# Embedding stage: one mean and variance for two normalizations, norm weight and bias moved into the attention's weights

**Profile.** One profiled execution on the slowest core, in us unless ns is written; L12 is line 12 of the kernel. 1 busy time (PEld: TensorE's weight loads), 2 busy tenths in 40 slices (PEclk: granted clock), 3 DMA queues, 4 the chain that ended last, 5 costly groups with the idle time before them and its releaser, 6 DMA issues. The chain is left out here.

```text
span 2180.7 us, 71723 instructions
## 1 busy us (share of the span) xinstructions
PE 1782.9 (82%) x29315; PEld 1129.2 (52%) x29316; DVE 1330.5 (61%) x2918; ACT 1155.9 (53%) x2338; POOL 1002.4 (46%) x707
## 2 busy tenths in 40 slices
PE   5557777610989999149999999999999999999967
PEld 4435555410778888025555555555555555555545
DVE  7958787750544554665565555555555555556568
ACT  3337776320544543246666666666666666666444
POOL 4510000145000000647777777777777777777521
PEclk9969999755999999569999999999999999999989
DMA  3251000113222221320000000000000000000001
GB/s 115 82 236 63 0 0 0 45 41 125 102 92 82 82 82 44 112 67 3 26 22 8 27 3 27 3 27 27 3 27 3 27 27 3 27 3 3 3 14 47
DMA packets 41111, 94.30 MB, mean 43 GB/s; under 512 B 5980, under 2 KB 23648, under 8 KB 38818
## 3 DMA queue, kind: packets, MB, share of 16 engines
q1 hardware_dynamic: 35700, 77.45, 10.3%
q0 software_dynamic: 4736, 12.85, 1.9%
q10 hardware_dynamic: 432, 0.39, 0.1%
HBM read 58.76 MB, written 31.92 MB: 42 GB/s over the span
## 5 line engine op out<-in xcount | busy, mean ns | idle before, releaser
L1671 PE MATMUL ps_kv<-layer_w_pair,pair 128*128 128x512 f16 x2304 | 562.0, 380 | 1.7 <-issue 1.7
L1497 POOL TENSOR_TENSOR kv_pair<-kv,kv_pair 128x1024 f16<-128x1024 f32 x192 | 409.8, 2134 | 293.0 <-ACT kv_pair L1538 292.9
L1600 DVE SCALAR_TENSOR_TENSOR kv<-ps_kv,kv_b 128x512 f32<-128x512 f32 x384 | 265.0, 690 | 350.4 <-PE ps_kv L1671 348.9
L1671 PEld LDWEIGHTS ps_kv<-layer_w_pair,pair 128*128 128x128 f16 x2304 | 209.7, 98 | 221.5 <-issue 4.5
L1538 ACT ACTIVATE kv_pair<-kv 128x1024 f16<-128x1024 f32 x192 | 201.1, 1047 | 137.1 <-DVE kv L1600 137.0
L130 PE MATMUL ps_q_or_x<-pair,layer_w_pair 128*128 128x392 f16 x1152 | 213.4, 334 | 7.2 <-PEq L1195 7.2
L1508 POOL TENSOR_TENSOR outer_pair<-outer,outer_pair 128x1024 f16<-128x1024 f32 x96 | 204.5, 2130 | 14.3 <-ACT outer_pair L1568 13.7
L130 PE MATMUL ps_q_or_x<-y_pair,layer_w_pair 128*128 128x392 f16 x1152 | 208.1, 331 | 1.2 <-DVE state L1627 1.2
L1545 ACT ACTIVATE state<-state,proj_b 128x392 f32<-128x392 f32 x176 | 99.8, 614 | 162.1 <-DVE state L1627 162.1
L130 PEld LDWEIGHTS ps_q_or_x<-pair,layer_w_pair 128*128 128x128 f16 x1152 | 105.0, 96 | 110.8 <-issue 30.7
L1627 DVE SCALAR_TENSOR_TENSOR state<-ps_q_or_x,state 128x784 f32<-128x784 f32 x96 | 93.6, 975 | 110.1 <-PE ps_q_or_x L130 110.1
(11 more groups left out here) (255 smaller groups left out, 3168.6 us busy)
## 6 DMA issues: line engine op xcount, KB each, us to landing
queue<-zeros SPq DMA_DIRECT2D x21, 512.0 KB, 5.6
patches<-in_patches_dram SPq DMA_DIRECT2D x25, 384.0 KB, 3.1
layer_w_raw<-in_qkv_w_dram SPq DMA_DIRECT2D x12, 768.0 KB, 4.2
expert_w_raw<-in_in_w_dram SPq DMA_DIRECT2D x8, 1024.0 KB, 4.8
expert_w_raw<-in_out_w_dram SPq DMA_DIRECT2D x8, 1024.0 KB, 7.3
x_tile<-queue SPq DMA_DIRECT2D x28, 256.0 KB, 2.8
answers<-y_tile SPq DMA_DIRECT2D x27, 256.0 KB, 2.2
answers<-zeros SPq DMA_DIRECT2D x8, 512.0 KB, 6.4
```

Of the source, the lines that this page charges most:

```text
L1497: pool.tensor_tensor(kv_pair[:, parity, j, LO], kv[:, j], kv_pair[:, parity, j, HI], ALU.subtract).then_inc(kv_split, 1)
L1600: dve.scalar_tensor_tensor(kv[:, j, p % BATCH, :], ps_kv[:, p % 2, :], 1.0 / WS, kv_b[:, s, :], ALU.mult, ALU.add).then_inc(kv_copied, 1)
L1671: mm = pe.matmul(ps_kv[:, p % 2, :], x, w_qkv[:, b, m, D:3 * D], start=(n == 0), stop=(n == len(terms) - 1))
```

**Old kernel.**

| what | value |
|---|---|
| time, median of 3 runs (range) | 2180.18 us (2178.96 to 2183.73) |
| the profiled execution's own time, its span | 2182.67 us, 2180.7 us |
| granted TensorE clock, mean of the span | 0.932 |
| busy over the span: PE, DVE, ACT, POOL | 82%, 61%, 53%, 46% |
| busy from 60 to 120 us: PE, DVE, ACT, POOL | 37.85, 59.22, 20.29, 30.05 us of 60 |

**Computes.**

```python
def _layernorm(x, axis=-1, eps=1e-05):
    m = jnp.mean(x, axis=axis, keepdims=True)
    v = jnp.var(x, axis=axis, keepdims=True)
    return (x - m) / jnp.sqrt(v + eps)

h = _L0_tok_ref(x, L0_tok_W, L0_tok_b)
h = h + _L0_attn_ref(_layernorm(h), norm_w, norm_b, qkv_w, qkv_b, proj_w, proj_b)
...

def _L0_attn_ref(x, norm_w, norm_b, qkv_w, qkv_b, proj_w, proj_b):
    mu = jnp.mean(x, axis=-1, keepdims=True)
    var = jnp.mean(jnp.square(x - mu), axis=-1, keepdims=True)
    h = (x - mu) / jnp.sqrt(var + LN_EPS) * norm_w + norm_b
    qkv = h @ qkv_w.T + qkv_b
    ...
    return a @ proj_w.T + proj_b + x
```

**Change tried.** Mean and variance of the embedding are taken once. The second normalization follows from them: its standard deviation is the square root of variance times (1 + eps) plus eps squared. VectorE makes two small pairs of numbers a token (reciprocals and shifts, and one plus the reciprocal), and ScalarE applies scale and shift twice to the tile: once into `n0`, which is transposed, and once in place into the residual. GpSimd's addition to the residual goes away. Norm weight and bias are multiplied into the attention's projection weights and bias by a new helper, `attention_constants`, whose loads are issued early in the embedding and whose arithmetic stands behind the embedding's tiles in each engine's queue. The lags and the order of the stages change in all queues; the first patches are loaded ahead of the embedding's weight. The diff, cut to its core:

```diff
...
+def attention_constants(nc, ctx, d):
+
+    def sb(name, shape, dt=F32):
+        return ctx.enter_context(nc.sbuf_tensor(name, shape, dt))
+
+    def sem(name):
+        return ctx.enter_context(nc.semaphore(name))
+
+    c = Prepared()
+    w_raw = sb("qkv_w_raw", [P, DC, 3 * D])
+    norm_w = sb("norm_w", [P, DC])
+    norm_ws = sb("norm_w_scaled", [P, DC])
+    norm_b = sb("norm_b", [P, DC])
+    norm_bs = sb("norm_b_columns", [P, DC, 33])
+    bias_raw = sb("qk_b_raw", [33, 2 * D])
+    bias = sb("qk_b", [33, 2 * D])
+    bias_hi = sb("qk_b_hi", [33, 2 * D], F16)
+    v_raw = sb("v_b_raw", [P, 6])
+    v_b = sb("v_b", [P, DC])
+    c.w_pair = sb("qkv_w_pair", [P, 2, DC, 3 * D], F16)
+    c.bias_rows = sb("qk_bias_rows", [P, 2 * D], F16)
+    c.v_bs = sb("v_b_scaled", [P, DC])
+    loaded, scaled, spread = sem("qkv_loaded"), sem("norm_w_times"), sem("norm_b_spread")
+    w_hi, summed, added, rounded = sem("qkv_w_hi"), sem("qkv_b_summed"), sem("qkv_b_added"), sem("qkv_b_hi")
+
+    def sync(sp):
+        sp.dma_start(w_raw[:, :, :], d["qkv0_w"]).then_inc(loaded, 16)
+        sp.dma_start(norm_w[:, :], d["norm_wcol"]).then_inc(loaded, 16)
+        sp.dma_start(norm_b[:, :], d["norm_bcol"]).then_inc(loaded, 16)
+        sp.dma_start(v_raw[:, :], d["qkv0_bcol"]).then_inc(loaded, 16)
+        for row in (0, 32):
+            sp.dma_start(bias_raw[row:row + 1, :], d["qkv0_b"][:, 0:2 * D]).then_inc(loaded, 16)
+
+    def scalar(act):
+        act.wait_ge(loaded, 96)
+        act.activation(norm_ws[:, :], norm_w[:, :], ACT.Copy, scale=WS).then_inc(scaled, 1)
+        act.wait_ge(scaled, 1)
+        for k in range(DC):
+            act.activation(c.w_pair[:, HI, k, :], w_raw[:, k, :], ACT.Copy, scale=norm_ws[:, k:k + 1]).then_inc(w_hi, 1)
+        act.wait_ge(added, 4)
+        act.activation(c.bias_rows[0:1, :], bias[0:1, :], ACT.Copy, scale=WS)
+        act.activation(bias_hi[32:33, :], bias[32:33, :], ACT.Copy, scale=WS).then_inc(rounded, 1)
+        act.activation(c.v_bs[:, :], v_b[:, :], ACT.Copy, scale=WS)
+
+    def vector(dve):
+        dve.wait_ge(loaded, 96)
+        for k in range(DC):
+            dve.tensor_copy(norm_bs[:, k, :], norm_b[:, k:k + 1].to_broadcast([P, 33])).then_inc(spread, 1)
+        dve.memset(c.bias_rows[:, :], 0.0).then_inc(added, 1)
+        for k in range(DC):
+            dve.wait_ge(w_hi, k + 1)
+            dve.scalar_tensor_tensor(c.w_pair[:, LO, k, :], w_raw[:, k, :], norm_ws[:, k:k + 1], c.w_pair[:, HI, k, :],
+                                     ALU.mult, ALU.subtract)
+        dve.wait_ge(summed, 1)
+        for row in (0, 32):
+            dve.tensor_tensor(bias[row:row + 1, :], c.ps_b[row:row + 1, :], bias_raw[row:row + 1, :], ALU.add).then_inc(added, 1)
+        dve.tensor_tensor(v_b[:, :], c.ps_v[:, 0:DC], v_raw[:, 4:6], ALU.add).then_inc(added, 1)
+        dve.wait_ge(rounded, 1)
+        dve.scalar_tensor_tensor(c.bias_rows[32:33, :], bias[32:33, :], WS, bias_hi[32:33, :], ALU.mult, ALU.subtract)
+
+    def tensor(pe):
+        pe.wait_ge(spread, DC)
+        for k in range(DC):
+            pe.matmul(c.ps_b[0:33, :], norm_bs[:, k, :], w_raw[:, k, 0:2 * D], start=(k == 0), stop=(k == DC - 1))
+        for m in range(DC):
+            for k in range(DC):
+                mm = pe.matmul(c.ps_v[:, m:m + 1], w_raw[:, k, 2 * D + m * P:2 * D + (m + 1) * P], norm_bs[:, k, 0:1],
+                               start=(m == 0 and k == 0), stop=(k == DC - 1), skip_group_check=True)
+        mm.then_inc(summed, 1)
+
+    c.sync, c.scalar, c.vector, c.tensor = sync, scalar, vector, tensor
+    return c
...
+        eps = sb("eps_a", [P, 2])
         stats = sb("stats", [P, 2, 6])
         mean_var = sb("mean_var", [P, 2, 2])
-        std = sb("std", [P, 2])
-        rstd = sb("rstd", [P, 2])
-        x0 = sb("x0", [P, 2, D])
-        stats2 = sb("stats2", [P, 2, 6])
-        mean_var2 = sb("mean_var2", [P, 2, 2])
-        std2 = sb("std2", [P, 2])
-        rstd2 = sb("rstd2", [P, 2])
+        std = sb("std", [P, 2, 2])
+        rstd = sb("rstd", [P, 2, 2])
+        shift = sb("shift", [P, 2, 2])
+        grow = sb("grow", [P, 2])
         n0 = sb("n0", [P, 2, D])
-        n1 = sb("n1", [P, 2, D])
         ps_embed = ctx.enter_context(nc.psum_tensor("ps_embed", [P, 2, 512], F32))
         ps_t = ctx.enter_context(nc.psum_tensor("ps_normed_t", [P, 2, 512], F32))
+        ahead.ps_b = ctx.enter_context(nc.psum_tensor("ps_qk_b", [P, 512], F32))
+        ahead.ps_v = ctx.enter_context(nc.psum_tensor("ps_v_b", [P, 512], F32))
...
-            sp.dma_start(w_raw[:, :, :], d["tok_w"]).then_inc(w_loaded, 16)
...
-            in_loop(sp, 0, TILES, load)
+            load(0, 0)
+            sp.dma_start(w_raw[:, :, :], d["tok_w"]).then_inc(w_loaded, 16)
+            load(1, 1)
+            ahead.sync(sp)
+            in_loop(sp, 2, TILES, load)
...
             def root(t, s):
                 act.wait_ge(h_known, t + 1)
-                act.activation(std[:, s:s + 1], mean_var[:, s, 1:2], ACT.Sqrt, bias=eps[:, 0:1]).then_inc(std_made, 1)
-
-            def root2(t, s):
-                act.wait_ge(x0_known, t + 1)
-                act.activation(std2[:, s:s + 1], mean_var2[:, s, 1:2], ACT.Sqrt, bias=eps[:, 0:1]).then_inc(std2_made, 1)
+                act.activation(std[:, s, 0:1], mean_var[:, s, 1:2], ACT.Sqrt, bias=eps[:, 0:1])
+                act.activation(std[:, s, 1:2], mean_var[:, s, 1:2], ACT.Sqrt, bias=eps[:, 1:2], scale=1.0 + EPS).then_inc(std_made, 1)
+
+            def norm(t, s):
+                if later(t):
+                    act.wait_ge(transposed, made(t - 2))
+                wait_apart(act, shift_made, 2 * t + 2, passed)
+                act.activation(n0[:, s:s + 1, :], residual[:, bass.ds(t, 1), :], ACT.Identity, bias=shift[:, s, 1:2],
+                               scale=rstd[:, s, 1:2]).then_inc(n0_made, 1)
+                row = residual[:, bass.ds(t, 1), :]
+                act.activation(row, row, ACT.Identity, bias=shift[:, s, 0:1], scale=grow[:, s:s + 1]).then_inc(residual_made, 1)
 
             def out_hi(t, s):
                 act.wait_ge(transposed, made(t))
                 act.activation(normed_t[:, HI, :, bass.ds(t * P, P)],
                                ps_t[:, s, 0:D].rearrange("p (c t) -> p c t", c=DC), ACT.Copy).then_inc(t_hi, 1)
 
-            act.wait_ge(ident_made, 3)
-            skewed(act, TILES, (0, hi), (2, root), (5, out_hi), (3, root2))
+            act.wait_ge(ident_made, 4)
+            skewed(act, TILES, (4, out_hi), (2, norm), (0, hi), (1, root))
+            ahead.scalar(act)
...
-            def add_x0(t, s):
-                pool.wait_ge(x0_made, t + 1)
-                row = residual[:, bass.ds(t, 1), :]
-                pool.tensor_tensor(row, row, x0[:, s:s + 1, :], ALU.add).then_inc(residual_made, 1)
-
-            skewed(pool, TILES, (0, lo), (3, add_x0))
+            skewed(pool, TILES, (0, lo))
...
             def h_mean_var(t, s):
-                if later(t):
-                    dve.wait_ge(x0_made, t - 1)
                 wait_apart(dve, h_summed, t + 1, passed)
                 dve.bn_aggr(mean_var[:, s, :], stats[:, s, :]).then_inc(h_known, 1)
 
             def invert(t, s):
+                if later(t):
+                    dve.wait_ge(n0_made, t - 1)
+                    dve.wait_ge(residual_made, t - 1)
                 dve.wait_ge(std_made, t + 1)
-                dve.reciprocal(rstd[:, s:s + 1], std[:, s:s + 1]).then_inc(rstd_made, 1)
-
-            def norm(t, s):
+                dve.reciprocal(rstd[:, s, :], std[:, s, :]).then_inc(rstd_made, 1)
+
+            def shifts(t, s):
                 dve.wait_ge(rstd_made, t + 1)
-                if later(t):
-                    dve.wait_ge(residual_made, t - 1)
-                    dve.wait_ge(n0_made, t - 1)
-                dve.tensor_scalar(x0[:, s:s + 1, :], residual[:, bass.ds(t, 1), :], mean_var[:, s, 0:1], rstd[:, s:s + 1],
-                                  ALU.subtract, ALU.mult).then_inc(x0_made, 1)
-
...
-            def plus_b(t, s):
-                dve.wait_ge(nw_made, t + 1)
-                dve.wait_ge(transposed, free(t))
-                dve.tensor_tensor(n1[:, s, :], n0[:, s, :], norm_b[:, :], ALU.add).then_inc(n1_made, 1)
+                dve.tensor_scalar(shift[:, s, :], rstd[:, s, :], mean_var[:, s, 0:1], -1.0, ALU.mult, ALU.mult).then_inc(shift_made, 1)
+                dve.tensor_scalar(grow[:, s:s + 1], rstd[:, s, 0:1], 1.0, None, ALU.add).then_inc(shift_made, 1)
...
-            skewed(dve, TILES, (0, make_h), (1, invert), (2, invert2), (0, h_stats), (2, norm2), (1, norm), (5, out_lo),
-                   (1, x0_stats), (0, h_mean_var), (2, times_w), (1, x0_mean_var), (2, plus_b))
+            skewed(dve, TILES, (1, invert), (0, make_h), (1, shifts), (0, h_stats), (4, out_lo), (0, h_mean_var))
+            ahead.vector(dve)
...
             def turn(t, s):
-                pe.wait_ge(n1_made, t + 1)
+                pe.wait_ge(n0_made, t + 1)
```

(101 more changed lines are left out.)

**Effect.** The kernel now needs 4.1% more time.

The changed kernel takes 2270.97 us (median of 4 runs, 2266.66 to 2276.9) against 2181.95 us for the kernel before, run beside it. The ratio is 1.0411, with a 95% interval of 1.0383 to 1.0439: 89 us slower.

A forecast was written before the change was run, and what follows sets the result against it. Bound: a one-tile latency loop through the embedding's queues. Some 23 tiles at 2.5 us more (58 us), 3 us more after the last tile, 3 us back: 58 us more, 2238 us, 2217 to 2270 us 8 times in 10.

The forecast's parts named there:

- The ring: Embedding loop: new queue orders make each tile wait for the previous one; about 6.7 us a tile at full clock.
- The link: Embedding: ScalarE's norm of tile i-2 waits for shifts VectorE issues behind make_h of i-1, itself behind matmuls; no separate size.
- The clock: Embedding's eighteen matmuls: 2.14 us a tile, up to 2.1 us more at half clock; likeliest tile 7.3 us.
- The tile before: Embedding in the kernel before: VectorE sets the pace, a tile every 4.77 us between GpSimd's subtraction starts.
- The two norm operations: ScalarE in the embedding: two operations priced like the eviction of the transposes, 0.76 us a tile together.
- The tail: Stretch after the embedding's last tile: grows by 3 us.
- the preparation of the weights: Attention's weights, prepared earlier: load latency leaves TensorE's 10.97 us wait, their ScalarE and VectorE chain stays; 3 us back.

**Why the prediction was right in its cause and too small in its size.**

**What happened.** The change took 70 us of busy time off VectorE, which had paced the embedding, and still made the kernel 89 us slower. The main cause is the new order of ScalarE's queue: it puts the high half of a tile behind the eviction of a transposed tile and behind norm, which wait, over TensorE's and VectorE's queues, for the matmuls of the tile just before. Every tile then runs through high half, low half, matmuls, eviction, norm before the next may begin: 8.5 us a tile in the steady loop (8.25 us averaged over it) where it had been 4.55 to 4.77 (4.40 averaged). That is shown: with the high half put at the head of ScalarE's list and nothing else altered, a tile took 4.18 us and the kernel 2167.26 us, 104 us less than the changed kernel and 0.6% less than the kernel before.

**The ring, foretold: right.** The prediction said that the new orders close a ring over one tile, so that the tile costs the sum of the latencies, about 6.7 us at the full clock, while every engine's own sum stays small. The trace has this chain: TensorE, ScalarE, GpSimd and VectorE each sit idle in it for half of a tile or more (TensorE 50%, VectorE 81%). Once extra matmuls held the clock up, a tile took 6.77 us.

**The link, foretold as VectorE's: half right.** The prediction closed the ring through norm, which waits for shifts that VectorE issues behind the eviction of the next matmuls. There is a second arm of nearly the same length: transposes that stand behind those matmuls on TensorE, and their eviction, which stands ahead of the high half on ScalarE. With the shifts moved ahead of the eviction alone the kernel took 2262.57 us, 8 us less, and the steady tile stayed at 8.53 us; with the high half ahead of norm but still behind the eviction it took 2224.83 us in one run. Only an order that frees the high half from both arms opened the ring. The prediction's sum did count the transposes' arm, so this moved its size little.

**The clock, the term that was mis-sized.** The prediction put the eighteen matmuls at 2.14 us, and allowed 0.6 us of the possible 2.1 us for a lower clock, for a tile of 7.3 us. Measured, the matmuls took 3.8 to 4.0 us in nearly every tile, at a granted clock of 0.56 to 0.64 over the loop: they begin after 4.2 to 4.4 us of idle time each, at the lower of the two levels, 1.2 GHz. With eight idle-filling matmuls added to each tile, whose results nothing uses, the clock came back to 0.94 to 1.00, the tile to 6.77 us and the kernel to 2240.42 us: the low clock cost some 30 of the 89 us. The Trainium skill describes this in "TensorE: Matmul & The Clock Gate", section "HAM oscillation — how this bites in real kernels": waits between short bursts of matmuls, there for a DMA, let the clock drop, and each burst then starts at half rate. The trace agrees for waits on other engines, with 4.02 us for matmuls that take 2.14 us at the full clock.

**The tile before, a second term.** The prediction took 4.77 us for a tile of the kernel before, from one step of its loop. Over the whole loop a tile took 4.40 us: some 9 us of growth that the sum left out (0.37 us for 24 tiles).

**The two norm operations.** Priced at 0.38 us each after ScalarE's eviction of the same shape out of PSUM, they take 0.60 and 0.58 us, and 1.00 us from the first's start to the high half behind them: 0.24 us a tile more than foretold, some 5 us in all.

**The tail and the preparation of the weights.** The prediction had the tail after the last tile 3 us longer and the attention's start 3 us sooner. From the last tile's GpSimd start to the last eviction it was 10.6 us where it had been 16.2 (the old chain had two normalizations to run out, each tile behind the other), and from there to the attention's first matmul 9.8 us against 10.5. So the forecast had the tail's sign wrong. The second stretch gained 0.7 us only: ScalarE's wait of 5.1 us for the weights' loads is gone, but the arithmetic that folds norm weight and bias into them is new there, 3.2 us of matmuls among it, and still stands behind the last tile.

**In sum.** Direction, cause and the ring's latency at full clock were right. The time missed because the ring's own consequence, a starved TensorE at half clock, was taken at a third of its size (0.6 us a tile for some 1.8), and further because the tile before was taken too long. That the forecast of 58 us more equals the 58 us that the ring costs at full clock is chance: some 14 of the forecast's 58 us (0.6 us for 23 tiles) were for the clock. Why the stages from the attention's first matmul on are 3.4 us shorter in the changed kernel's profiled execution stays open; runs of one kernel scatter by as much.

**What to carry to other kernels.**

Before work is moved between engines in a software pipeline, follow the chain from a stage of one tile to the same stage of the next through every in-order queue, not only through the data: an entry that waits late and stands ahead of an entry that starts the next tile turns a throughput loop into a latency loop. Put what begins the next tile at the head of its list, and try the order before judging the moved work: here one such entry was worth 104 us. Take the time of a tile from the first start to the last, not from one step. When such a ring leaves TensorE idle between short bursts, count its matmuls at the low clock from the start (4.02 us here, not 2.14), since the slow-down feeds back into the ring.

**What the runs showed of the hardware that was not expected.**

VectorE's shift on 128x2 elements takes 0.22 us in the changed kernel, where GpSimd is idle at that moment. With the high half at the head of ScalarE's list it meets GpSimd's subtraction and takes 1.45 us (start 98.86, end 100.31; GpSimd from 98.64 to 100.28), and with the shifts moved ahead of the eviction 1.13 us, again to GpSimd's end (100.34 against 100.33). VectorE's reciprocal on as many elements, begun during such a subtraction, takes 0.17 us (107.88 in the run with the filled TensorE), so it depends on the operation. It hardly depends on the size: in the kernel before the normalization of a whole tile was held for much the same time. It began at 63.84 during a subtraction (63.78 to 65.42); the second row shows it with GpSimd idle.

```profile
63.84 1.73 DVE L298 TENSOR_SCALAR n<-x,mean_var,rstd 128x256 f32<-128x256 f32 x1
...
119.44 0.40 DVE L298 TENSOR_SCALAR n<-x,mean_var,rstd 128x256 f32<-128x256 f32 x1
```

Over the 25 tiles that operation took 34.2 us, where 25 times 0.40 would be 10. So by this estimate some 24 of the 70 us of busy time that the change took off VectorE were this hold and not work.

The Trainium skill, "SBUF — State Buffer", section "Who interferes with whom", says that VectorE and GpSimd share one port pair and that this is an exclusive lock; the durations here agree with it. In the kernel with the high half first this hold stands in the chain of the 4.18 us tile: norm waits for the shifts (100.55), and the next high half stands behind norm and the roots (101.92). Earlier in the same loop the shift is not held: one begun at 26.17 takes 0.22 us and is over before GpSimd begins at 26.44. There six tiles took 20.89 us (GpSimd's starts at 19.57 and 40.46), 3.48 us each; from 48.71 on the shift is held and a tile takes 4.18 us. So the hold goes with some 0.7 us a tile. That it is the cause was read from the trace only.
